# A sorted segment-maximum layer: another order of work on four engines, the record selection in four f16 operations, shifts by column, and 56 steps in one turn of its loops

### What is the reference?

```python
h = jnp.maximum(_layernorm(x, axis=-1), 0.0)
x = x + _L0_gnn_ref(h, edge_index, W1, b1, W2, b2)     # per edge: relu([h_dst, h_src - h_dst] @ W1 + b1) @ W2 + b2, then the maximum per node
h = jnp.maximum(_layernorm(x, axis=-1), 0.0)
x = x + _L1_gnn_ref(h, src, dst, W_in, ...)            # means over in- and out-edges, then a GRU cell
```

### What does the change do?

Five things change, all in `layer_max_sorted` and `fixed_loop`.

1. `fixed_loop` takes a `span`, the number of steps in the loop's body. All engines of the first layer get `SPAN = 7 * UN` = 56: 24 steps are written out as before, four turns of 56 follow, and 13 remain. The second layer keeps 8.
2. `edge_slots` becomes `edge_ranks`, one `tensor_scalar` over 4 columns (record rank minus `first_rank`, f32), and four `tensor_scalar` of 128 f16 columns each, with the rank as a per-partition scalar.
3. `shifts` and `shifts1` become one `tensor_scalar` per column, three in each (the two columns of the gathered tiles are dropped). POOL's `normalize` no longer reads the shift: it subtracts the mean and multiplies by `rs`, and waits for `scales` alone. `averages` waits in return for POOL's `normalize` of two groups before.
4. `row_numbers`' first operation becomes a `tensor_scalar`.
5. The order of the stages on ACT, PE and DVE changes; `hidden` on ACT moves from lag 9 to lag 10.

```diff
-def fixed_loop(eng, total, stages):
+def fixed_loop(eng, total, stages, span=UN):
-    turns = (total - PEEL * UN) // UN
-    rest = total - (PEEL + turns) * UN
+    turns = (total - PEEL * UN) // span
+    rest = total - PEEL * UN - turns * span
...
-    with eng.Fori(0, turns) as i:
-        for n in range(PEEL * UN, (PEEL + 1) * UN):
+    if turns > 0:
+        with eng.Fori(0, turns) as i:
+            for n in range(PEEL * UN, PEEL * UN + span):
...
                 def normalize(st):
-                    after(pool, "rs", st, per=2)
+                    pool.wait_ge(S["rs"], st.count(4) - 3)
...
-                        G_.tensor_scalar(h[:, st.slot(2), 3 + q, :], xg[:, st.slot(4), q, :], rs[:, st.slot(4), 3 + q:4 + q],
-                                         nm[:, st.slot(4), 3 + q:4 + q], ALU.mult, ALU.add).then_inc(S["hg"], 1)
+                        G_.tensor_scalar(h[:, st.slot(2), 3 + q, :], xg[:, st.slot(4), q, :], mv[:, st.slot(2), 3 + q, 0:1], rs[:, st.slot(4), 3 + q:4 + q],
+                                         ALU.subtract, ALU.mult).then_inc(S["hg"], 1)
...
-                fixed_loop(act, G, [(11, gains_turned), (8, deviation), (4, sorted_edges), (13, normalize1), (9, columns), (8, normalize),
-                                    (12, deviation1), (9, hidden)])
+                fixed_loop(act, G, [(8, deviation), (11, gains_turned), (10, hidden), (4, sorted_edges), (9, columns), (12, deviation1), (8, normalize),
+                                    (13, normalize1)], SPAN)
...
-                fixed_loop(pe, G, [(10, messages), (9, turn_rows), (11, results), (3, sort), (9, mlp), (10, turn_gains)])
+                fixed_loop(pe, G, [(9, turn_rows), (11, results), (10, messages), (3, sort), (9, mlp), (10, turn_gains)], SPAN)
...
+                def edge_ranks(st):
+                    landed(v, d_win, st)
+                    after(v, "sorted", st, back=UN)
+                    V.tensor_scalar(slot[:, st.slot(UN), :], win[:, st.slot(UN), :, 0], first_rank[:, bass.ds(st.t, 1)], None,
+                                    ALU.subtract).then_inc(S["slot"], 1)
+
                 def edge_slots(st):
-                    landed(v, d_win, st)
                     after(v, "sorted", st, back=2)
-                    V.scalar_tensor_tensor(out=oneh[:, st.slot(2), :, :], in0=win[:, st.slot(UN), :, 0:1].broadcast_to([P, SPREAD, P]),
...
-                                           op0=ALU.subtract, op1=ALU.is_equal).then_inc(S["oneh"], 1)
+                    after(v, "slot", st)
+                    for c in range(SPREAD):
+                        V.tensor_scalar(oneh[:, st.slot(2), c, :], iota_slot[:, :], slot[:, st.slot(UN), c:c + 1], None,
+                                        ALU.is_equal).then_inc(S["oneh"], 1)
...
                 def shifts(st):
-                    v.wait_ge(S["rs"], st.count(2) - 1)
-                    V.scalar_tensor_tensor(out=nm[:, st.slot(4), :], in0=mv[:, st.slot(2), :, 0], scalar=-1.0, in1=rs[:, st.slot(4), :],
-                                           op0=ALU.mult, op1=ALU.mult).then_inc(S["rs"], 1)
+                    v.wait_ge(S["rs"], st.count(4) - 3)
+                    for q in range(TILES):
+                        V.tensor_scalar(nm[:, st.slot(4), q:q + 1], mv[:, st.slot(2), q, 0:1], rs[:, st.slot(4), q:q + 1], -1.0,
+                                        ALU.mult, ALU.mult).then_inc(S["rs"], 1)
...
-                fixed_loop(v, G, [(12, add_x), (10, run_maximum), (10, gains), (12, statistics1), (8, scales), (8, shifts), (12, averages1),
-                                  (5, row_numbers), (10, one_hot), (2, edge_slots), (12, scales1), (12, shifts1), (7, statistics), (7, averages)])
+                fixed_loop(v, G, [(12, add_x), (8, scales), (8, shifts), (12, statistics1), (5, row_numbers), (12, averages1), (2, edge_ranks),
+                                  (10, one_hot), (2, edge_slots), (12, scales1), (12, shifts1), (10, run_maximum), (7, statistics), (10, gains),
+                                  (7, averages)], SPAN)
```

More of the change, by code:

```diff
@@ L56, in count @@
     def count(self, per=1, back=0):
-        return (self.i * UN + (self.c - back + 1)) * per
+        return (self.i * self.span + (self.c - back + 1)) * per
     def landed(self, turns, back=0, per=16):
-        return (self.i * (UN // turns) + ((self.c - back) // turns + 1)) * per
+        return (self.i * (self.span // turns) + ((self.c - back) // turns + 1)) * per
 def loop(eng, turns, stages):
@@ L97, in fixed_loop @@
             if n - lag < rest:
-                stage(Step(turns, PEEL * UN + n - lag))
+                stage(Step(turns, PEEL * UN + n - lag, span))
 def build(nc, n_nodes, n_edges, x, src, dst, weights, out):
@@ L2027, in layer_max_sorted @@
         ps_m, ps_g, ps_k, ps_x = (ps(q) for q in ("m", "g", "k", "x"))
[L2029 removed]
+        names = ("weights const prep slot oneh sorted srt idx bn mv std rs h hg tn hT hidep hide msge scan gain scT gT oh "
                  "xp x1 bn1 mv1 std1 rs1 h1 q go").split()
[L2031 removed]
+        like = dict(oneh="pe", slot="dp", xp="ext", gT="hi", q="O", list_out0="t1", list_out1="t2")
         S = {q: env["named"](f"a_{like.get(q, q)}") for q in names}
@@ L2124, in carried @@
                     G_.tensor_tensor(q_rows[:, st.slot(4), :], x1s[:, st.slot(4), :], h1s[:, st.slot(4), :], ALU.add).then_inc(S["q"], 1)
-                fixed_loop(pool, G, [(6, gather), (8, normalize), (13, carried)])
+                fixed_loop(pool, G, [(6, gather), (8, normalize), (13, carried)], SPAN)
         @block.scalar
@@ L2137, in deviation @@
                     after(act, "mv", st, per=5)
-                    after(act, "rs", st, per=2, back=2)
+                    after(act, "rs", st, per=4, back=2)
                     A.activation(std[:, st.slot(2), :], mv[:, st.slot(2), :, 1], ACT.Sqrt, bias=eps[:, :]).then_inc(S["std"], 1)
                 def normalize(st):
-                    after(act, "rs", st, per=2)
+                    after(act, "rs", st, per=4)
                     after(act, "tn", st, back=2)
@@ L2172, in deviation1 @@
                     after(act, "mv1", st, per=3)
-                    after(act, "rs1", st, per=2, back=2)
+                    after(act, "rs1", st, per=4, back=2)
                     A.activation(std1[:, st.slot(2), :], mv1[:, st.slot(2), :, 1], ACT.Sqrt, bias=eps[:, :]).then_inc(S["std1"], 1)
                 def normalize1(st):
-                    after(act, "rs1", st, per=2)
+                    after(act, "rs1", st, per=4)
                     after(act, "q", st, back=4)
@@ L2196, in sort @@
                 def sort(st):
-                    after(pe, "oneh", st)
+                    after(pe, "oneh", st, per=4)
                     after(pe, "srt", st, per=2, back=1)
@@ L2284, in row_numbers @@
                     landed(v, d_gat, st, back=4, per=32)
-                    V.scalar_tensor_tensor(out=idx[:, st.slot(4), 0:1], in0=lst[:, st.slot(UN), 0:1], scalar=256.0, in1=lst[:, st.slot(UN), 1:2],
-                                           op0=ALU.mult, op1=ALU.add).then_inc(S["idx"], 1)
+                    V.tensor_scalar(idx[:, st.slot(4), 0:1], lst[:, st.slot(UN), 0:1], 256.0, lst[:, st.slot(UN), 1:2],
+                                    ALU.mult, ALU.add).then_inc(S["idx"], 1)
                     V.tensor_scalar(idx[:, st.slot(4), 1:2], lst[:, st.slot(UN), 2:3], base_f[:, bass.ds(st.t, 1)], 0.0,
@@ L2301, in averages @@
                     after(v, "std", st, back=2)
+                    after(v, "hg", st, per=2, back=2)
                     v.sem_inc(S["go"], 1)
```

27 lines of the change are left out of this document (14 added, 13 removed).

### What does the profiler show before the change?

One profiled execution on the slowest core, in us unless ns is written; L12 is line 12 of the kernel. 1 busy time (PEld: TensorE's weight loads), 2 busy tenths in 40 slices (PEclk: granted clock), 3 DMA queues, 4 the chain that ended last, 5 costly groups with the idle time before them and its releaser, 6 DMA issues. The chain is left out here.

```text
span 4213.2 us, 90188 instructions
## 1 busy us (share of the span) xinstructions
PE 3094.3 (73%) x18561; PEld 1986.2 (47%) x18561; DVE 3333.9 (79%) x12831; ACT 2072.6 (49%) x4963; POOL 2596.0 (62%) x2895
## 2 busy tenths in 40 slices
PE   0243347776666676666667649999999999999998
PEld 0111135555555555555555525555555555555554
DVE  8744448888888888888888758888888888888888
ACT  0000036666666666666666625555555555544544
POOL 0266646666666666666666546666666666666664
PEclk9966669999999999999999969999999999999999
DMA  1000036655555555555555446666666666666665
GB/s 46 1 1 1 1 53 112 110 101 104 102 100 103 108 105 103 101 102 105 102 109 105 107 103 171 169 170 170 169 170 169 170 169 170 169 169 169 171 168 132
DMA packets 513515, 490.40 MB, mean 116 GB/s; under 512 B 218529, under 2 KB 487329, under 8 KB 513153
## 3 DMA queue, kind: packets, MB, share of 16 engines
q1 hardware_dynamic: 454976, 385.28, 34.2%
q0 software_dynamic: 58304, 102.98, 17.8%
HBM read 331.19 MB, written 156.77 MB: 116 GB/s over the span
## 5 line engine op out<-in xcount | busy, mean ns | idle before, releaser
L2524 POOL DMA_INDIRECT s_rows<-h_dram,s_idx x1044 | 991.7, 950 | 535.6 <-DVE s_idx L2731 278.6
L2117 POOL TENSOR_SCALAR m_h<-m_xg,m_rs,m_nm 128x128 f32<-128x128 f32 x522 | 394.7, 761 | 560.1 <-DVE m_nm L2314 560.1
L2634 PE MATMUL sp_g<-s_wb,s_hT 128*128 128x512 f16 x2349 | 608.6, 379 | 0.0
L2647 PE MATMUL sp_g<-s_proj,s_onehot 128*128 128x384 f16 x3132 | 594.1, 326 | 0.0
L2108 POOL DMA_INDIRECT m_xg<-in_x_dram,m_idx x522 | 507.2, 972 | 130.6 <-issue 118.3
L2624 PE MATMUL sp_p<-s_lhs,s_dT 128*128 128x384 f32 x1044 | 463.8, 526 | 96.5 <-DVE s_proj L2759 95.8
L2555 ACT ACTIVATE s_proj<-sp_p,s_share 128x384 f16<-128x384 f32 (+1 forms) x522 | 298.0, 571 | 380.5 <-PE sp_p L2624 380.5
L2647 PEld LDWEIGHTS sp_g<-s_proj,s_onehot 128*128 128x128 f16 x3132 | 306.4, 98 | 231.2 <-issue 58.4
L2145 ACT ACTIVATE m_h<-m_x,m_nm,m_rs 128x128 f32<-128x128 f32 x783 | 328.2, 486 | 172.6 <-DVE m_nm L2314 170.5
L709 POOL DMA_INDIRECT lists_src<-p_ent,p_pos x256 | 249.4, 974 | 254.8 <-issue 222.8
L2759 DVE SCALAR_TENSOR_TENSOR s_proj<-sp_p,s_share,s_proj 128x384 f16<-128x384 f32 (+1 forms) x522 | 320.0, 613 | 76.2 <-ACT s_proj L2555 76.2
(11 more groups left out here) (261 smaller groups left out, 7705.2 us busy)
## 6 DMA issues: line engine op xcount, KB each, us to landing
m_x<-in_x_dram SPq DMA_DIRECT2D x261, 192.0 KB
h_dram<-m_h1s SPq DMA_DIRECT2D x261, 192.0 KB
q_dram<-m_q_rows SPq DMA_DIRECT2D x261, 192.0 KB
s_h_rows<-h_dram SPq DMA_DIRECT2D x261, 192.0 KB
s_q_rows<-q_dram SPq DMA_DIRECT2D x261, 192.0 KB
out_dram<-s_out_rows SPq DMA_DIRECT2D x261, 192.0 KB
s_erow<-lists_dst SPq DMA_DIRECT2D x261, 128.0 KB
s_erow<-lists_src SPq DMA_DIRECT2D x261, 128.0 KB
```

Source lines behind the costliest of these rows:

```text
L2117: G_.tensor_scalar(h[:, st.slot(2), 3 + q, :], xg[:, st.slot(4), q, :], rs[:, st.slot(4), 3 + q:4 + q], nm[:, st.slot(4), 3 + q:4 + q], AL ...
L2524: G_.indirect_dma_start(out=rows[:, s4, q, :], out_offset=None, in_=h1_dram[0:G * GROUP, :], in_offset=bass.IndirectOffsetOnAxis(ap=idx[:, ...
L2634: T.matmul(bank[:, t, :], hT[:, st.slot(4), of, t * P:(t + 1) * P], wb[:, w, :], start=(q == 0), stop=False, skip_group_check=True)
L2647: mm = T.matmul(ps_g[s2][:, t, 0:H3], onehot[:, st.slot(4), k, t * P:(t + 1) * P], proj[:, s2, k, w, :], start=False, stop=(k == 1 and w = ...
```

### How fast was the old version?

| | |
|---|---|
| runs, median of three | 4211.08 us |
| the profiled execution | 4215.18 us, span 4213.2 us |
| busy of the span: PE, DVE, ACT, POOL | 3094.3, 3333.9, 2072.6, 2596.0 us (73%, 79%, 49%, 62%) |
| window of the first layer (580 to 2,425 us): DVE busy, granted clock | 1513.4 of 1845 us, 0.93 |
| window of the second layer (2,425 to 4,213 us): PE busy, granted clock | 1640.0 of 1788 us, 0.98 |
| DVE line L2359 (three columns), mean | 710 ns, x261 |

### What did the forecast say?

DVE was taken as the bound, at 6.30 us per step plus 28 loop jumps of 6.53 us. From the profiled 4215.2 us, 158 (jumps) and 80 (step) go: 3977, or 3973 us against the median; range 3875 to 4085.

### What happened to the run time?

The kernel now needs 4.6% less time.

The changed kernel takes 4018.99 us in the median (4013.19 to 4022.81, four runs) beside 4210.91 us before (4210.19 to 4213.97): a ratio of 0.954, 95% interval 0.9524 to 0.9555. The forecast was 3973 us in 3875 to 4085. The profiled execution took 4021.37 us, 193.8 less than that of before. From the first `add_x` to the last it is 1622.8 us instead of 1810.0, so 187 of the 194 us lie in the part that the change touches.

The account below looks back on a forecast made before the run.

Parts of the forecast that it names:

- The jumps, -158: First layer's loop: 25 of 28 jumps back go at 6.53 us each, 163 us, less 5 us for those left.
- The 5 us added for the three dearer jumps: Loop's three remaining jumps, over a body seven times as long, may stop other engines too: 5 us extra, bounds 0 and 20.
- The stop belongs to the code: Rival, chance 0.05: DVE's stops come with every so many instructions, so the long body saves nothing; 4162 us.
- The step, -80: First layer's step on DVE falls from 6.30 to 5.98 us; 250 steps at 0.32 us save 80 us.
- -0.35 + 0.23 - 0.13 + 0.15 + 0.03: DVE's step, us: `shifts1` -0.35, `shifts` +0.23, record selection -0.13, `edge_ranks` +0.15, first row number with averages +0.03.
- "Nothing" for the orders of ACT and POOL: New stage orders on ACT, PE and POOL cost no time: 1.2 us or more of room per step, POOL's work fits.
- the term -0.35: DVE's `shifts1`: 0.74 us, waiting for POOL's `carried`, becomes three one-column operations, 0.39 us together; saves 0.35 per step.
- Scan and gain, -0.30: DVE's scan and gain: 0.65 us becomes 0.33 plus 0.02, the gain filling a wait for the statistics; saves 0.30 per step.
- `scales` behind `add_x`, "Nothing": DVE's `scales` directly after `add_x`: ACT's root begins early and `add_x` hides it, so no cost.
- The port, 0.05: DVE's new two- to four-column and f16 operations may wait for POOL: 0.05 us per step, bounds 0 and 0.45.
- The first rival: Chance 0.23: POOL's earlier `normalize` holds one of DVE's six operations 0.45 us each step; step 6.38 us, 4073 us.
- its own bounds: Per step on DVE: 0.4 to 1.2 us for six shifts, 0.52 to 0.92 for selection; said to give 5.6 to 6.25.

Follow-up runs that it names:

- span_alone: The kernel before with only the long turn of 56 steps, old orders and operations kept: 4049.67 us, ratio 0.9624 to before.
- span_8: The changed kernel with its loops back at 8 steps in a turn: 4138.03 us, ratio 0.9833 to before.
- orders_only: The changed kernel with selection, `shifts` and `shifts1` as single operations again; new orders and 56-step turn stay: 3806.92 us, ratio 0.9038 to before.
- shift1_stt: The changed kernel with `shifts1` as one operation over three columns again, `shifts` still by column: 3948.55 us, ratio 0.9377 to before.

### Why was the prediction right, and where it was not?

- **The jumps, -158.** Right where it was read: 158 us by span_alone, on the old orders and operations. On the new ones it is 123 by span_8, since the stops that go are cheaper there. The 5 us added for the three dearer jumps had the wrong sign (14.7 us for three, 4.9 each instead of 6.53).
- **"The stop belongs to the code".** Out: 28, 3 and 0 stops with 8, 56 and all steps in a turn. The Trainium skill (Runtime: NRT & Kernel Launch, "Instruction fetch mechanics") says that fetching runs ahead in sequence and that a taken branch out of the loaded pages stops it; the three counts agree. That the stop is a fetch is not shown by any run.
- **The step, -80.** Wrong in size: from span_alone to after it is 35 us, and its parts were much larger than forecast, with both signs. Orders: from span_alone to orders_only, 0.0586, or 247 us gained, where "Nothing" stood beside the 0.30 us (75 us) of scan and gain; POOL's earlier `normalize` is in these 247. Operations: from there to after, 211 us lost, where a small gain was forecast (-0.35 + 0.23 - 0.13 + 0.15 + 0.03 = -0.07 us per step).
- **The failed step, "Nothing" for the orders of ACT and POOL.** The prediction did see that h1, and so `carried`, come later, and asked only whether POOL's work still fits. It did not ask what `carried` would lie beside. That was the whole price of `shifts1`: three operations at 0.39 us were set against 0.74, when the new orders alone made it 0.14 (mean of shift1_stt). So the term -0.35 was counted for the split, and the split in fact costs 0.25 (0.39 against 0.14). The selection is a like case, and the prediction had it in its own terms: 0.19 of the 0.85 was a wait for ACT's root that the order removes, and 0.72 + 0.15 for four operations and ranks were already more than the 0.66 that is left. By the orders alone it is 0.67, and ranks and four operations take 0.92 in the mean. Which of the orders moves `carried` was not separated: in orders_only, with `shifts1` at 0.17 in the mean, `carried` waits for h1 in 36 steps of 261 only, so h1 is not the whole of it, and POOL's `normalize`, which no longer waits for the shift, may be as much.
- **Scan and gain, -0.30.** Right: the line of the table goes from 2.25 to 1.91.
- **`scales` behind `add_x`, "Nothing".** Wrong in the loop, by 0.16 us: `add_x` does hide the root, but not the sequencer's work behind it. Written out it is 0.45 in the changed kernel, and the term holds there.
- **The port, 0.05.** Too small. The one-hots go from 0.37 to 0.47 us in the mean over the loop's steps, `edge_ranks` takes 0.22 where it is 0.10 when free, the selection 0.71 where four free operations are 0.65: about 0.28. The first rival had the cause right (`normalize` begins when the gathers are done) and the place nearly (the one-hots and ranks ahead of the selection), and its 0.45 was too high.
- **The range.** It is narrower than its own bounds: 0.4 to 1.2 us for the six shifts and 0.52 to 0.92 for the selection, added up, move the step from 5.40 to 6.60, not from 5.6 to 6.25.
- **That the sum came near nonetheless** is the jumps' term, which is four fifths of the change, and luck: the two large parts of the step, 247 us gained and 211 lost, nearly cancel.

### What carries over to other kernels?

When a change both moves work and replaces operations, price every new operation in the new order: a wait that the order already removes can't be saved again by the operation, and the same split gained 71 us in one order and lost 69 in the other. Where one engine's operation is moved, ask what it now lies beside, not only whether it still fits. Where an operation waits for several engines, look in the trace at which instruction carries the wait that ends last, and at what the sequencer still runs behind it. Putting that wait last in the source gave back 32 us here and still left one instruction behind it; leaving out the waits that older ones imply gave back 52.

### What did the runs show of the hardware that was not expected?

- A register operation or a semaphore wait of DVE's sequencer took 0.06 to 0.09 us. Behind the wait that ends last it shows in full: 0.61, 0.55 and 0.45 us from `add_x` to the reciprocal with two, one and none, with counts from a register and, for the 0.55, with constants too.
- POOL's sum of two tiles (`carried`) held DVE's operation over three columns to its own end in all 591 cases; POOL's `normalize` of one tile did so in none of 338.
- The statistics have never waited for POOL: three take 0.65 to 0.68 us in the rows shown, with and without `carried` or `normalize` beside them, and one takes 0.26 to 0.30 in the loops of ten kernels, whatever POOL runs. The Trainium skill (SBUF — State Buffer, "Who interferes with whom") says that a DVE instruction with at most one SBUF input outside the 2-port modes doesn't contend with GpSimd; these rows agree, and so do the one-column shifts, 216 ns at most beside `normalize`.
- A jump over a body seven times as long was cheaper, not dearer: 4.9 us each in the changed kernel beside 6.53 before, and DVE's stop 3.0 us in span_alone (8.9 for 3) beside 5.5 before (152.6 for 28).
